# Reordered projections, gate and norm work, and key rows set apart by DMA copies from the second batch on

### What is the reference?

```python
xn = layernorm(x)                       # no scale or bias
# attention block, s:
x1 = layernorm(xn) * ln1_g + ln1_b
q, k, v = split(x1 @ in_proj_w.T + in_proj_b)   # 16 heads of 8
scores = q @ k.T / sqrt(8) + mask       # relative positions, causal
o = softmax(scores) @ v
a = xn + o @ out_w.T + out_b
s = a + relu((layernorm(a) * ln2_g + ln2_b) @ w1.T + b1) @ w2.T + b2
# gate, g:
xr = mu_r * xn + (1 - mu_r) * x_prev;  xk = mu_k * xn + (1 - mu_k) * x_prev
g = silu(sigmoid(xr @ W_r.T) * (square(relu(xk @ W_k.T)) @ W_v.T))
return x + s * g
```

### What was edited?

From batch 1 on, four DMAs for each batch copy every fourth row of `kT` into a zeroed `kM` buffer; two buffers are used in turn, the second is zeroed by GpSimd at the start. The order of the columns of the q and k weights is changed so that the rows of a group stand four apart. The projections of the batches 2 and 3 move from the steps 6 and 10 to 5 and 9, and with them the ScalarE work that takes them out of PSUM. The steps of gate work, second norms, residuals and of the second half of the MLP are moved as shown, and in step 15 the middle turn stands behind the value products.

```diff
         kT = sb("kT", [128, BATCHES, SEQ])
-        kM = sb("kM", [128, BATCHES, GROUPS, SEQ])
+        kM = sb("kM", [128, 2, GROUPS, SEQ])
...
         s_qps, s_kaps, s_q = sem("s_qps"), sem("s_kaps"), sem("s_q")
-        s_kT, s_first, s_km = sem("s_kT"), sem("s_first"), sem("s_km")
+        s_kT, s_first, s_km, s_kfill = sem("s_kT"), sem("s_first"), sem("s_km"), sem("s_kfill")
+        s_apart = [sem(f"s_apart{b}") for b in range(BATCHES)]
         s_vps, s_v = sem("s_vps"), sem("s_v")
...
+            def keys_apart(b):
+
+                sp.wait_ge(s_kT, b + 1)
+                if b == 1:
+                    sp.wait_ge(s_kfill, 1)
+                else:
+                    sp.wait_ge(s_sps, GROUP * GROUPS * (b - 1))
+                for grp in range(GROUPS):
+                    sp.dma_start(kM[grp:TILE:GROUPS, b % 2, grp], kT[grp:TILE:GROUPS, b]).then_inc(s_apart[b], 16)
+
             load_x(0)
...
             sp.dma_start(cst[:, C_MLP:C_ALL], consts[:, C_MLP:C_ALL]).then_inc(s_cmlp, 16)
+            for b in range(1, BATCHES):
+                keys_apart(b)
             for b in range(LAST):
...
-            def keys_apart(b):
-
-                first = 0 if b else 1
-                pool.wait_ge(s_kT, b + 1)
-                shape = [128, GROUPS - first, SEQ]
-                nc.gpsimd.tensor_tensor(kM[:, b, first:GROUPS], kT[:, b].unsqueeze(1).to_broadcast(shape),
-                                        cst[:, C_MASK + first:C_MASK + GROUPS].unsqueeze(2).to_broadcast(shape),
+            def first_apart():
+
+                pool.wait_ge(s_kT, 1)
+                shape = [128, GROUPS - 1, SEQ]
+                nc.gpsimd.tensor_tensor(kM[:, 0, 1:GROUPS], kT[:, 0].unsqueeze(1).to_broadcast(shape),
+                                        cst[:, C_MASK + 1:C_MASK + GROUPS].unsqueeze(2).to_broadcast(shape),
                                         ALU.mult).then_inc(s_km, 1)
...
             pool.wait_ge(s_cqk, 16)
-            keys_apart(0)
+            first_apart()
+            nc.gpsimd.memset(kM[:, 1], 0.0).then_inc(s_kfill, 1)
             for s in range(ALL_GROUPS):
-                for b, at in chains(s):
-                    if at == 2:
-                        power2(b)
-                        norm2(b)
+                if s in (7, 11):
+                    power2(s // GROUPS - 1)
+                    norm2(s // GROUPS - 1)
                 less_max(s)
...
                     differences(0)
-                    keys_apart(1)
                 if s == 5:
...
                     differences(1)
-                if s == 7:
-                    keys_apart(2)
-                if s == 10:
+                if s == 8:
+                    without_down(0)
+                if s == 11:
                     square(1)
-                if s == 11:
-                    keys_apart(3)
                 if s == 12:
+                    without_down(1)
                     finish(0)
+                if s == 14:
+                    power2(LATE)
+                    norm2(LATE)
                 if s == 15:
                     finish(1)
-                for b, at in chains(s):
-                    if at == 0 and b < LAST:
-                        residual(b)
-                    if at == 5:
-                        without_down(b)
+                if s in (5, 9, 13):
+                    residual(s // GROUPS - 1)
             residual(LAST)
...
                 if s == 6:
-                    values(1)
-                if s == 7:
                     queries(2)
...
                 if s == 10:
-                    relu_k(1)
-                if s == 11:
                     queries(3)
...
                     exponentiate(g, 0)
+                    if s == 6:
+                        values(1)
+                    if s == 10:
+                        relu_k(1)
                     exponentiate(g, 1)
...
                         middle_stats(b)
-                    if at == 5:
-                        gate_down(b)
+                if s == 10:
+                    gate_down(0)
+                if s == 13:
+                    gate_down(1)
                 if s == 0:
...
                     product(0)
-                if s == 7:
-                    mix(1, xkT, C_MK, s_xk, s_kps)
                 if s == 8:
                     gates(0)
+                    mix(1, xkT, C_MK, s_xk, s_kps)
+                if s == 9:
                     mix(1, xrT, C_MR, s_xr, s_rps)
...
                     product(1)
-                if s == 14:
+                if s == 15:
                     gates(1)
...
                     pe.wait_ge(s_q, b + 1)
-                    pe.wait_ge(s_km, b + 1)
+                    pe.wait_ge(s_apart[b], 16 * GROUPS)
                 if g == 0:
...
                         ps = claim(f"psS{j}", (s_max, GROUP * g + j + 1))
-                    nc.tensor.matmul(ps[:, 0:TILE], qT[rows, b, 0:TILE], kM[rows, b, grp, 0:TILE], start=True, stop=True)
+                    nc.tensor.matmul(ps[:, 0:TILE], qT[rows, b, 0:TILE], kM[rows, b % 2, grp, 0:TILE], start=True, stop=True)
                 for j in range(GROUP):
                     rows = slice(ROWS * j, ROWS * (j + 1))
-                    nc.tensor.matmul(bank[f"psS{j}"][:, TILE:SCORES], qT[rows, b, TILE:SEQ], kM[rows, b, grp, :],
+                    nc.tensor.matmul(bank[f"psS{j}"][:, TILE:SCORES], qT[rows, b, TILE:SEQ], kM[rows, b % 2, grp, :],
                                      start=True, stop=True).then_inc(s_sps, 1)
...
                     turn_scores(s - TURN_LAG, 1)
-                if s == 15:
-                    turn_middle(LATE)
-                    turn_scores(s - TURN_LAG, 2)
-                    weigh_values(6)
-                elif s % 2 == 1 and s >= 3:
+                if s % 2 == 1 and s >= 3:
                     weigh_values((s - 3) // 2)
...
                     attend(s // GROUPS - 1)
-                if s in (7, 11):
+                if s in (7, 11, 15):
                     turn_middle(s // GROUPS - 1)
...
                     mix_r(0)
+                if s == 5:
+                    project_qk(2)
                 if s == 6:
                     mix_y(0)
-                    project_qk(2)
                 if s in (8, 12):
                     up(s // GROUPS - 2, 1)
-                if s in (10, 14):
-                    down_half(s // GROUPS - 2, 0)
-                    down_half(s // GROUPS - 2, 1)
+                if s == 9:
+                    project_qk(3)
                 if s == 10:
-                    project_qk(3)
+                    down_half(0, 0)
+                    down_half(0, 1)
+                if s == 13:
+                    down_half(1, 0)
+                    down_half(1, 1)
                 if s == 11:
...
     by_tile = np.array([group_heads(grp) for grp in range(GROUPS)])
-    order = (by_tile.T[:, :, None] * HEAD_DIM + np.arange(HEAD_DIM)).reshape(-1)
-    mask = (np.arange(EMB)[:, None] // HEAD_DIM % GROUPS == np.arange(GROUPS)[None, :]).astype(np.float32)
+    order = (by_tile.T[:, None, :] * HEAD_DIM + np.arange(HEAD_DIM)[:, None]).reshape(-1)
+    mask = (np.arange(EMB)[:, None] % GROUPS == np.arange(GROUPS)[None, :]).astype(np.float32)
     w_q, w_k, w_v = a["L0_attn_in_proj_w"].reshape(3, EMB, EMB)
```

### Where does the old version spend its time?

The page is one execution under the profiler, slowest core; times in us unless marked ns, Lnnn a source line. Parts: engine busy times, 40 slices in busy tenths (PEclk is TensorE's granted clock), DMA queues, the critical chain, the costliest instruction groups (busy, mean ns, idle before and its releaser), DMA issues. The chain is left out here.

```text
span 107.2 us, 2762 instructions; the slowest of 8 cores (104.1 to 107.2 us)
## 1 busy us (share of the span) xinstructions
PE 92.2 (86%) x925; PEld 68.6 (64%) x925; DVE 76.1 (71%) x383; ACT 64.9 (61%) x144; POOL 66.3 (62%) x91
## 2 busy tenths in 40 slices
PE   5967899899999999399999996599999289979780
PEld 2334597667778877287759865497688167656570
DVE  4476998998968899988688597195995953066241
ACT  5024868998868697537996757186976462630310
POOL 8668689993519399823173999461739899002900
PEclk9999999999999999967999999999999976999999
DMA  3899992000000000000000000001000001000011
GB/s 60 148 254 227 337 318 87 0 0 3 6 0 0 0 9 3 0 0 0 6 0 0 0 9 0 0 0 49 6 0 0 0 3 49 6 3 0 0 49 49
DMA packets 3214, 4.51 MB, mean 42 GB/s; under 512 B 256, under 2 KB 2432, under 8 KB 3200
## 3 DMA queue, kind: packets, MB, share of 16 engines
q1 hardware_dynamic: 3200, 4.34, 14.6%
HBM read 3.81 MB, written 0.52 MB: 40 GB/s over the span
## 5 line engine op out<-in xcount | busy, mean ns | idle before, releaser
L680 DVE CUSTOM_DVE_ANT_0 score<-psS,relA 128x128 f32<-128x128 f32 (+1 forms) x128 | 36.8, 353 | 8.4 <-PE psS L959 8.0
L343 POOL TENSOR_TENSOR score<-negmax,score 128x256 f32<-128x256 f32 (+1 forms) x32 | 25.8, 828 | 23.4 <-DVE negmax L680 23.4
L510 ACT ACTIVATE prob<-psB 128x512 f32<-128x512 f32 x48 | 27.0, 592 | 17.2 <-PE psB L866 16.8
L866 PE MATMUL psB<-cst,score 128*128 128x128 f32 x192 | 29.1, 290 | 0.7 <-ACT prob L510 0.6
L866 PEld LDWEIGHTS psB<-cst,score 128*128 128x128 f32 x192 | 22.1, 147 | 8.7 <-issue 6.4
L502 ACT ACTIVATE score<-score,negmax 128x128 f32<-128x128 f32 (+1 forms) x52 | 20.1, 448 | 3.7 <-DVE negmax L680 3.7
L956 PE MATMUL psS<-kM,qT 32*128 32x128 f32 x128 | 10.2, 320 | 5.0 <-issue 3.9
L996 PE MATMUL psQ<-prob,vst 128*32 128x256 f32 (+1 forms) x256 | 13.3, 351 | 0.0
L956 PEld LDWEIGHTS psS<-kM,qT 32*128 32x128 f32 x128 | 6.6, 182 | 9.6 <-issue 6.3
L959 PE MATMUL psS<-kM,qT 32*128 32x256 f32 x128 | 11.0, 381 | 0.0
L680 DVE DVE_READ_ACCUMULATOR2_ANT negmax<- 128x1 f32 x128 | 10.6, 83 | 0.0
(11 more groups left out here) (128 smaller groups left out, 139.6 us busy)
## 6 DMA issues: line engine op xcount, KB each, us to landing
relA<-in_rel_qk SPq DMA_DIRECT2D x4, 512.0 KB, 9.6
cst<-in_consts SPq DMA_DIRECT2D x1, 704.0 KB, 10.5
xin<-in_x SPq DMA_DIRECT2D x4, 128.0 KB, 6.2
out<-yo SPq DMA_DIRECT2D x3, 128.0 KB, 1.8
cst<-in_consts SPq DMA_DIRECT2D x1, 256.0 KB, 8.8
cst<-in_consts SPq DMA_DIRECT2D x1, 200.5 KB, 4.2
out<-yo SPq DMA_DIRECT2D x2, 64.0 KB, 1.6
```

What stands on the lines that cost most here:

```text
L343: ins = nc.gpsimd.tensor_tensor(rows, top, rows, ALU.subtract)
L510: nc.scalar.activation(prob[:, g % HELD, i], bank[f"psB{i % 2}"][:], ACT.Exp).then_inc(s_prob, 1)
L680: ins = nc.vector.tensor_tensor_reduce(out=score[:, g % 2, j, keys], in0=bank[f"psS{j}"][:, keys], in1=relA[:, n % HEADS, SEQ - (t + 1) * ...
L866: return nc.tensor.transpose(dst, src, ident)
```

### What were the times without the change?

| what | before |
| --- | --- |
| time, median of 2 runs | 109.24 us (109.18 to 109.29) |
| the profiled execution's own time | 108.96 us |
| its span on the slowest core | 107.2 us |
| spans of the 8 cores | 104.1 to 107.2 us |
| mean granted TensorE clock of the cores | 0.968 to 0.996 |
| PE busy | 92.2 us (86%) |
| DVE busy | 76.1 us (71%) |
| POOL busy | 66.3 us (62%) |
| ACT busy | 64.9 us (61%) |

### What happened to the run time?

The edit saved 4.8% of the run time.

| what | before | after |
| --- | --- | --- |
| time, median | 109.42 us (10 runs; the first two gave 109.24) | 103.86 us (11 runs) |
| ratio | | 0.952 (95% interval 0.948 to 0.956) |
| span of the profiled execution, slowest core | 107.2 us | 100.7 us |
| spans of the 8 cores in it | 104.1 to 107.2 us | 100.0 to 100.7 us |

The kernel became about 5.5 us faster. Medians are of all runs; slow runs, in which one die took over 1% longer than the other at a lower clock or which were over 1.5% above the fastest of their kernel, are left out of every ratio. The execution that the profile shows took 102.53 us; in it no core's clock fell before 95 us.

A forecast was written before the change was run, and what follows sets the result against it. TensorE was taken to carry the kernel from about 20 to 90 us; 6.2 us of waits and 3.2 us of clock, less about 1 us for the fill and 1.5 us for returning losses, gave 102.2 us, range 99.4 to 105.8.

The forecast's parts named there:

- TensorE's three long waits, 6.2 us, go: Two waits before a batch's first score products, 3.9 us together, and 2.3 us for the third batch's normalised middle, are removed.
- Copies made a step earlier are hidden by a step of about 5 us: Four 32 KB copies per batch replace GpSimd mask passes; 64 KB stores landed in 1.6 us, so a step should hide them.
- Zeroing the second key buffer costs about 1 us: Early GpSimd fill of one buffer: at most a mask pass, 1.8 us, probably half exposed; about 1 us taken off.
- 1.5 us for waits that come back and for a drop of clock on some core: Taken off the gain for waits that come back on VectorE or a drop of clock on some core: 1.5 us.
- the 3.2 us that lowered clocks were to give back: TensorE's granted clock of 0.66 over 45 to 50 us and 0.71 over 85 to 90 us costs 3.2 us.
- The sum: 6.2 us of waits plus 3.2 us of clock, less about 1 and 1.5 us: 7 us less, 102.2 us.
- The strongest other way, copies as late as the masks, 107.8 us: Score waits and clock losses stay, only 2.3 us go, fill costs 0.9 us: 107.8 us; within 2% had chance 0.10.

### Why was the prediction right, and which terms were off?

The main cause of the measured outcome is that the keys of a batch now stand ready when TensorE comes to them. Before, GpSimd's mask pass, which sets the key rows of a group apart, stood behind the second norm and a score pass; TensorE waited 1.8 and 2.1 us for it, and then often ran at a lowered clock. The number that shows it: in the new order with the masks back in their old place the kernel took 107.85 us, with the same masks a step earlier, ahead of two score passes and the second norm, 104.0 us, and with the DMA copies 103.86 us. A smaller second cause is the order of steps 13 to 15: with it put back, but for one block of turned scores, the kernel took 106.48 us, of which, as an estimate from cores without a clock fall, some 0.9 us goes with that block.

- *TensorE's three long waits, 6.2 us, go.* Right: the waits for the masks and for the second norm, 1.77, 2.09 and 2.31 us on a core without a clock fall, are all gone from the list of waits.
- *Copies made a step earlier are hidden by a step of about 5 us.* Right. A copy landed 1.8 us after its issue, the four of a batch took 2.4 us to issue, and nothing was waited for. In the old order, with the copies alone, the two waits were down from 3.9 to between 0.5 and 1.4 us together, by core. The prediction did not see that the copies are not needed: with the projections a step earlier, mask passes of the same 1.9 us, a step earlier too, gave the same time.
- *Zeroing the second key buffer costs about 1 us.* Too much. The fill took 0.95 us and delayed the first turned scores by 0.3 us, and by step 4 nothing was left of that: from the first score product to that of step 4 it took 16.58 us, against 16.74 before.
- *1.5 us for waits that come back and for a drop of clock on some core.* This term was mis-sized; the runs put it at about 4.0. On a core without a clock fall, 6.17 us of removed waits gave 3.85 us. A wait for the bank of the values (0.74 us) took the place of much of the first; in step 15 TensorE ran into VectorE and ScalarE, and of 2.31 us only 0.76 were kept. That is 2.3 us back. And of the 3.2 us that lowered clocks were to give back, about half came: the slowest core had two falls before (107.2 us, against 104.1 on a core with none), and in most timed runs after it has one still (102.0 us at 0.983, against about 100.3 at 1.000), which is 1.7 us. The prediction also read the clock on one core: there the second wait left it whole, while on four others it fell behind just that wait.
- *The sum.* 9.4 us of waits and clock less 4.0 is 5.4 us; 109.24 less 103.86 is 5.4 us. The forecast took off 2.5 and said 102.2 us; the 1 us too much for the fill made up, by luck, for part of what was too little for waits and clock.
- *The strongest other way, copies as late as the masks, 107.8 us.* It did not come. Masks in their old place, in the new order, gave 107.85 us, but that the price was met is in part luck: that run has no fill, 2.5 us of score waits where the price left 3.9, and one clock fall on most of its cores.

On the clock the traces agree with each other: between 20 and 90 us it falls, in every kernel, only behind the long waits that this kernel has. Before, that is behind all three; with the copies alone, and with the old order of steps 13 to 15, from 80 us; with masks in the old place and the new order, from 45 us and not from 80; with masks early nowhere. In the kernel before, three cores fell behind the first and the third wait and four behind the second. Besides, it fell on some cores of the variants ahead of 20 us, while the work starts up. In the change's own profiled execution no core had a fall before 95 us, so where the one fall of its timed runs stands is not shown; in the two variants that have none of the long waits it stood ahead of 20 us. The Trainium skill, "TensorE: Matmul & The Clock Gate", section "What's actually happening", says that a hardware monitor passes all or half of the clock's pulses by how busy the engine has been lately (2.4 or 1.2 GHz). These traces agree as to the place: between 20 and 90 us the falls stand behind waits of 1.7 to 2.3 us. In every profiled execution that had a fall ahead of 90 us, the slowest core was one with a fall; why the same wait is followed by one on some cores and not on others, the traces do not show.

A further effect of the mask pass stood in the rows and was not counted. VectorE's product of heads and sums ahead of step 8 took 1.78 us beside the pass before and 0.29 us without it after, on core 4:

```profile
43.37 1.90 POOL L320 TENSOR_TENSOR kM<-kT,cst 128x1024 f32<-128x1024 f32 x1
43.63 1.78 DVE L707 TENSOR_TENSOR on<-heads,rsum 128x128 f32<-128x128 f32 x1
...
44.90 0.29 DVE L717 TENSOR_TENSOR on<-heads,rsum 128x128 f32<-128x128 f32 x1
```

The Trainium skill, "SBUF — State Buffer", section "Terms", says of the port pair that VectorE and GpSimd share: "held for the full instruction". The rows agree: in the run with masks back in the old place this product began at 44.48, GpSimd's pass ended at 46.06, and VectorE's product at 46.20. What this cost is not shown apart; TensorE was waiting for the same pass at the time.

### What carries over to other kernels?

When an engine waits for a small pass, look first at what stands ahead of that pass in its engine's list: with its input ready a step earlier, moving the pass a step up gave all that taking it off the engine gave. Value a removed wait by who comes next: here 6.2 us of waits were worth 3.9, because other engines' waits stood close behind. And take the time from the slowest core: on 8 cores each long wait was also followed by a clock fall of 1.2 to 1.9 us on some of them, so its removal can be worth more than a core without a fall shows.

### What did the runs show that was not expected?

- Waits of 1.8 to 2.3 us, each the same on all cores, were followed by a clock fall on some cores and on others not; in the kernel before, eight cores had 0, 1 or 2 falls, and spans of 104.1, 105.3 to 106.0, and 106.8 to 107.2 us.
- Four copies of 32 KB inside the core's memory, issued from one queue, took 2.3 to 2.4 us to issue and 1.8 us each to land; in the old order TensorE began 3.7 us after the keys had left PSUM: twice the 1.9 us of the GpSimd pass that the copies replace. They helped because they waited for nothing else: the GpSimd pass, begun some 7 us earlier, gave the same time.
